# The masked h sums move: from rows stored ready-summed in DRAM to sums formed in place on VectorE in the second phase

## The chip, the cores and the metric

The kernel runs on all 8 cores of one Trainium2 chip. Each core computes 2,048 of the 16,384 rows on its own, with its own copy of the weights; the cores exchange nothing. The time is that of the slowest core, in microseconds (us) on the device, as the median of several executions. Beside it one execution was profiled, and its trace is what is read here.

## The reference, cut to what matters

```python
x = x + layernorm(attn(layernorm(x)))        # attn: two weighted running sums along each row
x = x + layernorm(ffn(layernorm(x)))

def ffn(x, w_gate, w_up, w_down):            # H = 2048, I = 8192
    h = silu(x @ w_gate) * (x @ w_up)
    h_sparse = keep_2_largest_abs_of_4(h)    # "masked h" below
    return h_sparse @ w_down
```

On one core `x` is 2048 x 2048, `w_gate` and `w_up` are 2048 x 8192, `w_down` is 8192 x 2048.

## The kernel before, in words

**First phase.** The rows lie in four groups of 512 (`NG = 4`). The attention part runs first on VectorE and ScalarE, tile by tile of 128 rows, and goes on beside the first matmuls. Then come 64 units, each one row group times 512 columns of I; a unit has 4 slots, and a slot is 32 matmuls of 128x512 (lines L632 and L635) for gate and up. ScalarE applies silu (L997), VectorE multiplies (L786) and, once per unit, forms the mask and the masked h (L790 to L810). SyncE stores the masked h to the DRAM tensor `hsd` (`store_h`, L416 to L420). A slot may start when VectorE has multiplied the slot three before it (L627), so TensorE waits if VectorE is late.

**Second phase.** The product of masked h and `w_down` is done with a seven-product scheme for 2x2 blocks, twice: row groups 0 and 1 (P = 0), then 2 and 3 (P = 1). The seven products run in the order M1, M7, M4, M5, M2, M3, M6, each in four pieces of 64 matmuls (L662); I number the pieces n = 0 to 55, 28 for each P. A piece reads `pa` (128x4096, a sum or a block of masked h, 1 MB) and `pb` (128x8192, a sum or a block of `w_down`, 2 MB). Five of the seven products (all but M4 and M3) want a sum or difference of two blocks of masked h. The results of a product stand in all eight PSUM banks: ScalarE copies them out (L1026) and VectorE adds or subtracts (`add`, L818, L820) and takes statistics (L827). From M5 on, the next product's first matmul in bank i waits for VectorE's `add` of the product before in that bank (`evacuated`, L640 to L653). When four row tiles have all their blocks, `final` (L830 to L848) takes a normalisation step on VectorE with the rows `yb` loaded from DRAM; ScalarE finishes (L1013) and GpSimd issues the stores `out` and the next `yb` load.

**Who forms the sums before.** The `w_down` sums: `sum_w` on VectorE (L747 to L758) in 32 steps from unit 16 to unit 62, two buffers `wf`, stored to `wdc`. The sums of masked h: 16 items in the first phase (`A_ITEMS`). For each, SyncE loads four blocks back from `hsd` into `aw` (`load_aw`, L431), VectorE forms five results (`sum_a`, L760 to L771), and SyncE stores them to `hcd` (`store_aw`, L443). The last item comes after the last unit. In the second phase `pa` is then loaded ready-made from `hcd`.

**The order on the queues.** Everything on SyncE is one list in program order: a wait at its head holds all that stands behind it. `load_pb(n)` and `load_pa(n)` wait until the piece that used the buffer is done (`piece_done`), with five buffers of each. All instructions of VectorE are a list in program order as well.

Of the kernel before, what the change touches and what calls it, by code (L numbers as in the profile page):

```python
# [161 lines left out]
for _q in range(NSLOT):  # L162
# [8 lines left out]
PRODS = 7  # L171
M1, M7, M4, M5, M2, M3, M6 = range(PRODS)
# [3 lines left out]
NPB = 5  # L176

COMB = {M5: 0, M7: 1, M6: 2, M1: 3, M2: 4}

NWI = NCH // 2  # L180
W_UNIT = [16 + 46 * k // (NWI - 1) for k in range(NWI)]
W_AT = {u: k for k, u in enumerate(W_UNIT)}
WSLOT = {M5: 0, M1: 1, M2: 2, M3: 3, M6: 4, M7: 5, M4: 6}

A_ITEMS = [(17, 0, 3), (20, 0, 4), (23, 0, 0), (26, 1, 0), (29, 0, 1), (32, 1, 1),
           (35, 0, 2), (38, 1, 2), (41, 1, 3), (44, 1, 4), (48, 0, 5), (51, 1, 5),
           (55, 0, 6), (58, 1, 6), (63, 0, 7), (NU, 1, 7)]
# [27 lines left out]
def build_core():  # L215
# [12 lines left out]
    hc_d = nc.dram_tensor("hcd", [NP, 5, 2 * NS, 128, 4 * G], BF16, kind="Internal").ap()  # L228
    hs_d = nc.dram_tensor("hsd", [NG, NSP, 128, 4 * G], BF16, kind="Internal").ap()
# [3 lines left out]
    with st:  # L233
# [33 lines left out]
        def AA(name, cols, dt, off):  # L267
# [16 lines left out]
               for i in range(NWP + NE)]  # L284
# [51 lines left out]
        d_wf = [sem(f"d_wf{i}") for i in range(2)]  # L336
# [3 lines left out]
        d_ws = [sem(f"d_ws{i}") for i in range(2)]  # L340
        d_aw = sem("d_aw")
        s_aw = sem("s_aw")
        d_as = sem("d_as")
        d_pb = [sem(f"d_pb{i}") for i in range(NPB)]
        d_pa = [sem(f"d_pa{i}") for i in range(NPB)]
# [48 lines left out]
        def _(y):  # L394
# [295 lines left out]
        def _(v):  # L690
# [159 lines left out]
            for P in range(NP):  # L850
# [20 lines left out]
                for rt in range(4):  # L871
                    final(8 * P + rt)
# [199 lines left out]
```

## Time and profile before

| | us |
|---|---|
| median of 3 executions | 2725.4 (2722.88 to 2729.45) |
| the profiled execution | 2719.84 |
| its slowest core (core 6), first to last instruction | 2718.3 |
| its fastest core | 2707.4 |
| TensorE busy on core 6 | 2556.0 (94%) |
| VectorE busy | 1289.3 (47%) |
| ScalarE busy | 633.8 (23%) |
| DMA traffic | 590.84 MB, mean 217 GB/s |

TensorE is busy 94% of the span. It cannot begin before 113.9 us, since the attention part of the first row group must be done; the rest of its idle time is single waits, which the groups of rows below list. The share of the other engines is an average over stages and says little; what counts is whether one of them is late where TensorE waits.

### The profile page before, as it was taken

To read this page: it belongs to the slowest core of one execution; us is meant where nothing else is said; L and a number is where in the kernel's file an instruction comes from. 1 tells how busy PE (TensorE), PEld (TensorE's weight loads), DVE (VectorE), ACT (ScalarE), POOL (GpSimd) and SP (SyncE) were. 2 spreads that over 40 slices of the span, in tenths; PEclk is the share of its full clock that TensorE was granted. 3 is DMA by queue.
4 is the path that set the end of the run, shared out by engine and by line. 5 is a ranking of instruction groups with operands and counts; after the bars stand their busy time and mean duration, and the time that the engine had idled before them with its cause. 6 is when DMAs were issued, how large, how long until landed. Compare 5 with 4: busy or idle time off the path is not lost.

```text
span 2718.3 us, 30881 instructions; the slowest of 8 cores (2707.4 to 2718.3 us)
## 1 busy us (share of the span) xinstructions
PE 2556.0 (94%) x11793; PEld 1169.8 (43%) x12032; DVE 1289.3 (47%) x1394; ACT 633.8 (23%) x860; POOL 136.2 (5%) x261
## 2 busy tenths in 40 slices
PE   0499999999999999899999999999989999999998
PEld 0244444444444444344444444444434444444443
DVE  7999889354555444545465454554200124200135
ACT  5787776211111111111111111111000001200003
POOL 1011000000000000000000000000000000000001
PEclk9999999999999999999999999999999999999999
DMA  9899767669999999999997887966798668985566
GB/s 196 166 187 201 180 140 135 149 150 231 219 233 222 223 214 227 220 228 214 237 227 163 221 203 209 230 174 183 239 303 292 229 226 283 330 296 230 232 232 217
DMA packets 128496, 590.84 MB, mean 217 GB/s; under 512 B 10208, under 2 KB 10208, under 8 KB 110944
## 3 DMA queue, kind: packets, MB, share of 16 engines
q1 hardware_dynamic: 62160, 386.98, 43.0%
q0 software_dynamic: 37008, 143.15, 32.2%
q10 hardware_dynamic: 29184, 58.72, 9.4%
q8 instruction: 98, 1.61, 0.3%
q14 instruction: 46, 0.38, 0.1%
HBM read 531.67 MB, written 167.77 MB: 257 GB/s over the span
## 4 chain that ended last, share of the span: by engine, by line
PE 78%; DMA 15%; DVE 4%; issue 2%; ACT 1%; SPq 0%; POOL 0%; DVEq 0%; ACTq 0%; POOLq 0%
PE ps L635 28%; PE ps L632 26%; PE ps L662 24%; DMA aw<-hsd 7%; DMA hcd<-ax 5%; DMA yb<-yd 1%; DMA pa<-hcd 1%; DMA bb_s<-bb 1%; DMA out<-ch 1%; DVE S L717 0%; PE ps L610 0%; DMA xt<-x 0%; DVE S L724 0%; DVE S L728 0%; DVE xt L741 0%
## 5 line engine op out<-in xcount | busy, mean ns | idle before, releaser
L635 PE MATMUL ps<-vT,wpk 128*128 128x512 bf16 x4096 | 1555.8, 380 | 9.7 <-ACT vT L966 0.8
L632 PE MATMUL ps<-vT,wpk 128*128 128x512 bf16 x3929 | 1493.3, 380 | 16.8 <-DVE h L786 16.8
L662 PE MATMUL ps<-pb,pa 128*128 128x512 bf16 x3512 | 773.3, 380 | 18.6 <-DMA pa<-hcd 11.7
L632 PEld LDWEIGHTS ps<-vT,wpk 128*128 128x128 bf16 x4096 | 400.8, 98 | 503.3 <-issue 22.6
L635 PEld LDWEIGHTS ps<-vT,wpk 128*128 128x128 bf16 x4096 | 401.1, 98 | 483.2 <-issue 3.4
L662 PEld LDWEIGHTS ps<-pb,pa 128*128 128x128 bf16 x3584 | 351.0, 98 | 440.7 <-issue 19.7
L786 DVE TENSOR_TENSOR h<-sg,ps 128x512 bf16<-128x512 f32 x256 | 175.1, 685 | 650.5 <-ACT sg L997 646.3
L997 ACT ACTIVATE sg<-ps 128x512 f32<-128x512 f32 x256 | 152.4, 596 | 1237.1 <-PE ps L635 1200.4
L818 DVE TENSOR_TENSOR ch<-ch,ps 128x512 f32<-128x512 f32 x64 | 43.8, 684 | 398.3 <-ACT ch L1026 225.6
L559 POOL DMA_DIRECT2D wpk<-gu x208 | 110.0, 534 | 1668.8 <-PE ps L635 1595.2
L1026 ACT COPY ch<-ps 128x512 f32<-128x512 f32 x64 | 36.8, 588 | 366.5 <-PE ps L662 366.5
L610 PE MATMUL ps<-eye_s,vst 128*128 128x128 bf16 x256 | 20.1, 242 | 105.7 <-ACT vst L952 105.7
L810 DVE TENSOR_TENSOR h<-h,habs 128x2048 bf16<-128x2048 bf16 x64 | 78.4, 1225 | 7.0 <-DVE habs L807 0.5
L807 DVE TENSOR_TENSOR habs<-habs,t 128x2048 bf16<-128x2048 bf16 x64 | 78.4, 1225 | 6.7
L846 DVE SCALAR_TENSOR_TENSOR ch<-ch,rz,yb 128x1024 f32<-128x1024 f32 x32 | 39.6, 1280 | 71.7 <-DMA yb<-yd 71.7
L711 DVE TENSOR_TENSOR_SCAN S<-dvc,S 128x2048 f32<-128x2048 f32 x16 | 70.8, 4424 | 1.3
L717 DVE TENSOR_TENSOR_SCAN S<-dvc,u 128x2048 f32<-128x2048 f32 x16 | 70.7, 4418 | 0.2
L764 DVE TENSOR_TENSOR aw<-aw 128x2048 bf16<-128x2048 bf16 x16 | 19.5, 1221 | 100.1 <-DMA aw<-hsd 100.1
L610 PEld LDWEIGHTS ps<-eye_s,vst 128*128 128x128 bf16 x256 | 18.2, 109 | 109.2 <-issue 106.4
L820 DVE TENSOR_TENSOR ch<-ch,ps 128x512 f32<-128x512 f32 x32 | 21.9, 684 | 88.5 <-ACT ch L1026 88.5
L1013 ACT ACTIVATE ch<-ch,nbz 128x1024 f32<-128x1024 f32 x32 | 36.7, 1148 | 98.9 <-DVE ch L846 98.1
L590 POOL DMA_DIRECT2D out<-ch x30 | 15.8, 532 | 757.2 <-ACT ch L1013 755.4
(68 smaller groups left out, 1163.9 us busy)
## 6 DMA issues: line engine op xcount, KB each, us to landing
pb<-wdc SPq DMA_DIRECT2D x56, 2048.0 KB, 10.6
wpk<-gu POOLq DMA_DIRECT2D x208, 512.0 KB, 18.3
wf<-wd SPq DMA_DIRECT2D x32, 2048.0 KB, 19.8
wdc<-wo ACTq DMA_DIRECT2D x32, 1792.0 KB, 35.5
pa<-hcd SPq DMA_DIRECT2D x40, 1024.0 KB, 12.6
hsd<-h SPq DMA_DIRECT2D x64, 512.0 KB, 13.5
aw<-hsd SPq DMA_DIRECT2D x32, 1024.0 KB, 21.0
hcd<-aw SPq DMA_DIRECT2D x16, 1536.0 KB, 25.0
```

Source lines behind the costliest of these rows:

```text
L559: p.dma_start(out=wpk[BUF[n]][:, q * HB:(q + 1) * HB], in_=gu_d[c, :, q * HB:(q + 1) * HB]).then_inc(d_wg[BUF[n]], 16)
L632: t.matmul(gp[q % 3], wp[:, 256 * k:256 * k + 128], mv, start=(k == 0), stop=(k == KT - 1), skip_group_check=True)
L635: mm = t.matmul(pp[q % 3], wp[:, 256 * k + 128:256 * k + 256], mv, start=(k == 0), stop=(k == KT - 1), skip_group_check=True)
L662: mm = t.matmul(bank[i], pa[n % NPB][:, c * G + rt * 128:c * G + rt * 128 + 128], pb[n % NPB][:, c * HD + q * 512:c * HD + q * 512 + 512], ...
L711: v.tensor_tensor_scan(S0[:, :], dvc[:, 0:1].broadcast_to([128, D]), S0[:, :], 0.0, ALU.mult, ALU.add).then_inc(s_att, 1)
L717: v.tensor_tensor_scan(S1[:, :], dvc[:, 1:2].broadcast_to([128, D]), u_[:, :], 0.0, ALU.mult, ALU.add).then_inc(s_att, 1)
L786: v.tensor_tensor(hb[:, r * G:(r + 1) * G], sg[q % 2][:, :], pp[q % 3], ALU.mult).then_inc(s_h, 1)
L807: v.tensor_tensor(h3, h3, t1[:, :].unsqueeze(1).broadcast_to([128, 4, G]), ALU.is_ge).then_inc(s_msk, 1)
L810: v.tensor_tensor(hb[:, :], hb[:, :], habs[:, :], ALU.mult).then_inc(s_hs, 1)
L818: v.tensor_tensor(c, c, bank[i], ALU.add).then_inc(s_za, 1)
L846: v.scalar_tensor_tensor(zc, zc, rz[:, i:i + 1], yb[yi][:, c * HD:(c + 1) * HD], ALU.mult, ALU.add).then_inc(s_o, 1)
L997: s.activation(sg[q % 2][:, :], gp[q % 3], AF.Silu).then_inc(s_silu, 1)
```

## The change

The 16 items in the first phase are gone, with `aw`, `ax`, `hcd`, their loads, sums and stores. `hsd` is laid out so that one load fetches the 128x4096 block of one row group and one half of I for a piece. In the second phase SyncE loads the first operand into `pa` and, for 40 of the 56 pieces, the second into a new buffer `pc` (two of them); `pb` goes from five buffers to four. VectorE forms each sum in place in `pa` (`sum_h`), three pieces ahead (`AHEAD = 3`) in its own list, and TensorE waits for that sum. `steps` places the sums among the adds, and places `final` of the earlier row tiles between them, one after each sum. `wf` and `wo` have three buffers instead of two.

```diff
-NPB = 5
-COMB = {M5: 0, M7: 1, M6: 2, M1: 3, M2: 4}
+AHEAD = 3
+NPB, NPA, NPS = 4, 5, 2
+PARTS = {M1: ((0, 0), (1, 1)), M7: ((0, 1), (1, 1)), M4: ((1, 1), None),
+         M5: ((0, 0), (0, 1)), M2: ((1, 0), (1, 1)), M3: ((0, 0), None),
+         M6: ((1, 0), (0, 0))}
+SUMMED = [n for n in range(NP * NPC) if PARTS[n % NPC // NS][1]]
+SUM_N = {n: c for c, n in enumerate(SUMMED)}
...
-            def load_aw(n):
...
-            def store_aw(n):
...
+            def load_pc(n):
+                c = SUM_N[n]
+                b = c % NPS
+                if c >= NPS:
+                    y.wait_ge(s_pc, c - NPS + 1)
+                else:
+                    y.wait_ge(s_gu, LAST[[NL - 5, NL - 3][c]] + 1)
+                y.dma_start(out=pc[b][:, :], in_=part(n, 1)).then_inc(d_pc[b], 16)
...
             for n in range(NPB, NP * NPC):
                 load_pb(n)
-                load_pa(n)
+                if n + 1 < NP * NPC:
+                    load_pa(n + 1)
+                if n in SUM_N:
+                    load_pc(n)
...
-                        t.wait_ge(d_pa[n % NPB], 16 * (n // NPB + 1))
+                        if n in SUM_N:
+                            t.wait_ge(s_pc, SUM_N[n] + 1)
+                        else:
+                            t.wait_ge(d_pa[n % NPA], 16 * (n // NPA + 1))
...
-            sum_a(NA - 1)
+            for n in range(AHEAD):
+                sum_h(n)
...
+            def sum_h(n):
+                if n not in SUM_N:
+                    return
+                c = SUM_N[n]
+                a, b = pa[n % NPA][:, :], pc[c % NPS][:, :]
+                v.wait_ge(d_pa[n % NPA], 16 * (n // NPA + 1))
+                v.wait_ge(d_pc[c % NPS], 16 * (c // NPS + 1))
+                if n % NPC // NS in (M7, M6):
+                    v.tensor_tensor(a, a, b, ALU.subtract).then_inc(s_pc, 1)
+                else:
+                    v.tensor_tensor(a, a, b, ALU.add).then_inc(s_pc, 1)
...
+            def steps(P, p, k0, k1, tiles=()):
+                for sc in range(k0, k1):
+                    sum_h(P * NPC + p * NS + sc + AHEAD)
+                    if sc < len(tiles):
+                        final(tiles[sc])
...
             for P in range(NP):
+                steps(P, M1, 0, 4, range(8 * P - 4, 8 * P) if P else ())
+                steps(P, M7, 0, 4)
+                steps(P, M4, 0, 4)
                 for i in range(8):
                     v.wait_ge(s_zc, zc_n(P, M4, i))
                     add(P, i, 0, 0, ALU.add)
+                steps(P, M5, 0, 4)
...
-                for rt in range(4):
-                    final(8 * P + rt)
+                steps(P, M6, 0, 4, range(8 * P, 8 * P + 4))
```

**VectorE, from the end of the first phase to the adds of M4.** Before, the last mask (L810) is followed by the last item of the sums (L764 to L771, on `aw`), then the adds of M4, in ScalarE's copies `ch`:

```order
L807 TENSOR_TENSOR habs<-habs,t_70 128x2048 [waits s_msk]
L810 TENSOR_TENSOR h_64<-h_64,habs 128x2048 [waits s_msk]
L764 TENSOR_TENSOR aw<-aw 128x2048 [waits d_aw]
L765 TENSOR_TENSOR ax<-aw 128x2048
L767 TENSOR_TENSOR aw<-aw 128x2048 [waits s_aw]
L769 TENSOR_TENSOR aw<-aw 128x2048 [waits s_aw]
L771 TENSOR_TENSOR aw<-aw 128x2048 [waits s_aw]
```

Now, the last mask is L782, and the sums `pa<-pa,pc` follow: those of pieces 0 to 7, then those of 12, 13 and 14 (products M5), and only then the adds of M4:

```order
L782 TENSOR_TENSOR h_64<-h_64,habs 128x2048 [waits s_msk]
L745 TENSOR_TENSOR pa_81<-pa_81,pc_86 128x4096 [waits d_pa0,d_pc0]
L745 TENSOR_TENSOR pa_82<-pa_82,pc_87 128x4096 [waits d_pa1,d_pc1]
L745 TENSOR_TENSOR pa_83<-pa_83,pc_86 128x4096 [waits d_pa2,d_pc0]
L745 TENSOR_TENSOR pa_84<-pa_84,pc_87 128x4096 [waits d_pa3,d_pc1]
L743 TENSOR_TENSOR pa_85<-pa_85,pc_86 128x4096 [waits d_pa4,d_pc0]
L743 TENSOR_TENSOR pa_81<-pa_81,pc_87 128x4096 [waits d_pa0,d_pc1]
L743 TENSOR_TENSOR pa_82<-pa_82,pc_86 128x4096 [waits d_pa1,d_pc0]
L743 TENSOR_TENSOR pa_83<-pa_83,pc_87 128x4096 [waits d_pa2,d_pc1]
L745 TENSOR_TENSOR pa_83<-pa_83,pc_86 128x4096 [waits d_pa2,d_pc0]
L745 TENSOR_TENSOR pa_84<-pa_84,pc_87 128x4096 [waits d_pa3,d_pc1]
L745 TENSOR_TENSOR pa_85<-pa_85,pc_86 128x4096 [waits d_pa4,d_pc0]
L791 TENSOR_TENSOR ch_100<-ch_100,ps 128x512 [waits s_zc] x2
```

The sum of piece 0 stands behind the last mask, and the sum of piece 14 stands ahead of the adds of M4, whose last piece is 11.

**VectorE, the end of product M6 of P = 0.** Now the last sum of this stretch (piece 30, `pa_81<-pa_81,pc_86`), then `final` of row tile 3 (L807 to L819), then M6's adds (L791) and statistics (L800):

```order
L745 TENSOR_TENSOR pa_81<-pa_81,pc_86 128x4096 [waits d_pa0,d_pc0]
L807 BN_AGGR mvz<-st6z 128x2 [waits s_zs]
L814 SCALAR_TENSOR_TENSOR nbz<-mvz,rz,ncs 128x1 [waits s_rz]
L819 SCALAR_TENSOR_TENSOR ch_103<-ch_103,rz,yb_93 128x1024 [waits d_yb1]
L819 SCALAR_TENSOR_TENSOR ch_111<-ch_111,rz,yb_93 128x1024
L791 TENSOR_TENSOR ch_96<-ch_96,ps 128x512 [waits s_z,s_za]
L800 BN_STATS st6z<-ch_96 128x6 [waits s_za]
```

Before, the four `final` stood ahead of the same adds with no sum between them.

**SyncE, the loads for pieces 12 to 14.** Before, two loads for each piece:

```order
L466 DMA pb_88<-wdc 128x8192 [waits s_z]
L487 DMA pa_83<-hcd 128x2x2048 [waits s_z,d_as]
L466 DMA pb_89<-wdc 128x8192 [waits s_b]
L487 DMA pa_84<-hcd 128x2x2048 [waits s_b,d_as]
L466 DMA pb_90<-wdc 128x8192 [waits s_b]
L487 DMA pa_85<-hcd 128x2x2048 [waits s_b,d_as]
```

Now three: `pb` of piece n, `pa` of piece n + 1, `pc` of piece n:

```order
L431 DMA pb_88<-wdc 128x8192 [waits s_b]
L450 DMA pa_84<-hsd 128x4096 [waits s_b]
L459 DMA pc_86<-hsd 128x4096 [waits s_pc]
L431 DMA pb_89<-wdc 128x8192 [waits s_b]
L450 DMA pa_85<-hsd 128x4096 [waits s_b]
L459 DMA pc_87<-hsd 128x4096 [waits s_pc]
L431 DMA pb_90<-wdc 128x8192 [waits s_b]
L450 DMA pa_81<-hsd 128x4096 [waits s_b]
L459 DMA pc_86<-hsd 128x4096 [waits s_pc]
```

`pb` of piece n now waits for piece n - 4 to be done, and `pc` of the same piece is issued after it.

## Rows read from the trace of the kernel before

**Rows 1.** The page's head: span, and the range over the cores.
```profile
span 2718.3 us, 30881 instructions; the slowest of 8 cores (2707.4 to 2718.3 us)
```
**Rows 2.** TensorE's waits on core 6: total us, times, longest us.
```profile
PE ps L632 <- DVE h L786: 16.8, 3, 10.3
PE ps L662 <- DMA pa<-hcd: 11.7, 1, 11.7
PE ps L662 <- ACT ch L1026: 3.2, 2, 3.0
```
**Rows 3.** Timeline of SyncE's issues in the second phase: start us, us, what.
```profile
2301.39 0.32 SPq L466 DMA_DIRECT2D pb<-wdc  x1
2301.86 0.53 SPq L487 DMA_DIRECT2D pa<-hcd  x1
2315.20 0.32 SPq L466 DMA_DIRECT2D pb<-wdc  x1
```
**Rows 4.** Timeline of TensorE: start us, us, what; starts of both phases, the end.
```profile
113.93 0.63 PE L635 MATMUL ps<-vT,wpk 128*128 128x512 bf16 x1 [0.78 <-ACT vT L966]
...
1914.86 25.41 PE L662 MATMUL ps<-pb,pa 128*128 128x512 bf16 x114
...
2375.40 331.31 PE L662 MATMUL ps<-pb,pa 128*128 128x512 bf16 x1499 [0.22 <-ACT ch L1026]
```
**Rows 5.** The chain that ended last: start us, us, what.
```profile
148.77 0.89 PE ps L610 x16
...
1940.21 27.99 DMA aw<-hsd
...
1978.10 17.53 DMA pa<-hcd
```
**Rows 6.** A stretch behind a wait: busy us of each engine, PEclk, DMA share, GB/s.
```profile
1137.00:1143.00 6.00, 5.78 (x16) 2.16 (x16) 5.38 (x9) 0.28 (x1) 0.00 (x0) 0.58 1.01 247
```
**Rows 7.** Groups by line on VectorE: busy us, mean ns | idle before.
```profile
L796 DVE TENSOR_TENSOR mx<-habs 128x1024 bf16<-128x1024 bf16 x64 | 44.3, 693 | 7.0 <-DVE habs L790 0.5
...
L818 DVE TENSOR_TENSOR ch<-ch,ps 128x512 f32<-128x512 f32 x64 | 43.8, 684 | 398.3 <-ACT ch L1026 225.6 <-PE ps L662 172.7
...
L767 DVE TENSOR_TENSOR aw<-aw 128x2048 bf16<-128x2048 bf16 x16 | 19.6, 1225 | 1.7
```
**Rows 8.** Timeline of VectorE: the last mask of the first phase.
```profile
1921.59 1.23 DVE L810 TENSOR_TENSOR h<-h,habs 128x2048 bf16<-128x2048 bf16 x1
```
**Rows 9.** Tile pa, core 6, 2110 to 2260 us: issue to landing.
```profile
DMA to landing us min/median/max: 12.0/12.6/13.0
```
**Rows 10.** Tile pb, core 6, same stretch: issue to landing.
```profile
DMA to landing us min/median/max: 9.6/10.4/11.0
```
**Rows 11.** Tile pa, core 0, same stretch: issue to landing.
```profile
DMA to landing us min/median/max: 9.7/9.9/10.7
```
**Rows 12.** The stretch 2268 to 2375 us: columns as in rows 6.
```profile
2268.00:2375.00 107.00, 103.56 (x472) 46.83 (x481) 30.81 (x43) 21.00 (x32) 12.63 (x24) 1.00 1.00 325
```
**Rows 13.** Tile pa, core 6, 2268 to 2375 us: issue to landing.
```profile
DMA to landing us min/median/max: 22.1/28.7/34.8
```
**Rows 14.** Timeline of VectorE: parts of one `final`.
```profile
2316.70 0.24 DVE L834 BATCH_NORM_AGGREGATE mvz<-st6z 128x2 f32<-128x24 f32 x1
...
2317.87 2.48 DVE L846 SCALAR_TENSOR_TENSOR ch<-ch,rz,yb 128x1024 f32<-128x1024 f32 x2
```
**Rows 15.** Timeline of ScalarE: the last finish of P = 0, then the copies of M1.
```profile
2370.39 2.34 ACT L1013 ACTIVATE ch<-ch,nbz 128x1024 f32<-128x1024 f32 x2 [13.68 <-DVE ch L846]
2372.64 2.51 ACT L1026 COPY ch<-ps 128x512 f32<-128x512 f32 x5
```
**Rows 16.** Tile yb, core 6, 2640 to 2690 us: issue to landing.
```profile
DMA to landing us min/median/max: 8.3/10.0/15.0
```
**Rows 17.** Timeline of VectorE in the last product: M6's first and last add.
```profile
2682.71 0.69 DVE L818 TENSOR_TENSOR ch<-ch,ps 128x512 f32<-128x512 f32 x1 [1.01 <-PE ps L662]
...
2706.89 0.69 DVE L818 TENSOR_TENSOR ch<-ch,ps 128x512 f32<-128x512 f32 x1 [0.26 <-PE ps L662]
```

More of the change, by code:

```diff
@@ L227, in build_core @@
     wdc_d = nc.dram_tensor("wdc", [PRODS, NS, 128, 8 * HD], BF16, kind="Internal").ap()
[L228 to L229 removed]
+    hs_d = nc.dram_tensor("hsd", [NG, 2, NS, 128, 8 * G], BF16, kind="Internal").ap()
     y_d = nc.dram_tensor("yd", [R, D], F32, kind="Internal").ap()
@@ L335, in build_core @@
         d_hs = [sem(f"d_hs{i}") for i in range(3)]
-        d_wf = [sem(f"d_wf{i}") for i in range(2)]
+        d_wf = [sem(f"d_wf{i}") for i in range(3)]
         s_wv = sem("s_wv")
@@ L339, in build_core @@
         s_wb = sem("s_wb")
[L340 to L343, printed above, removed]
+        d_ws = [sem(f"d_ws{i}") for i in range(3)]
         d_pb = [sem(f"d_pb{i}") for i in range(NPB)]
-        d_pa = [sem(f"d_pa{i}") for i in range(NPB)]
+        d_pa = [sem(f"d_pa{i}") for i in range(NPA)]
+        d_pc = [sem(f"d_pc{i}") for i in range(NPS)]
+        s_pc = sem("s_pc")
         d_yb = [sem(f"d_yb{i}") for i in range(4)]
@@ L466, in load_pb, with part @@
                 y.dma_start(out=pb[b][:, :],
                             in_=wdc_d[WSLOT[p], sc, :, :]).then_inc(d_pb[b], 16)
+            def part(n, j):
+                P, p, sc = n // NPC, n % NPC // NS, n % NS
+                a, half = PARTS[p][j]
+                if P == 0 and p == M1:
+                    hs_stored(y, d_hs, UAT[1, 4 * sc + 3])
+                return hs_d[2 * P + a, half, sc, :, :]
             def load_pa(n):
-                P, p, sc = n // NPC, n % NPC // NS, n % NS
@@ L505, in _ @@
                     if r == 0 and u == W_UNIT[0] - 1:
[L506 to L511 removed]
+                        for k in range(3):
+                            load_wf(k)
+                    if r == 2 and u - 1 in W_AT and W_AT[u - 1] + 3 < NWI:
+                        load_wf(W_AT[u - 1] + 3)
                     if r == 3:
[L513 to L514 removed]
                         if u == NU - 3:
@@ L747, in sum_w @@
             def sum_w(k):
-                v.wait_ge(d_wf[k % 2], 16 * (k // 2 + 1))
-                b22, b11, b12, b21 = (wf[k % 2][:, j * HD:(j + 1) * HD] for j in range(4))
-                o = {p: wo[k % 2][:, j * HD:(j + 1) * HD] for p, j in WSLOT.items()}
+                v.wait_ge(d_wf[k % 3], 16 * (k // 3 + 1))
+                b22, b11, b12, b21 = (wf[k % 3][:, j * HD:(j + 1) * HD] for j in range(4))
+                o = {p: wo[k % 3][:, j * HD:(j + 1) * HD] for p, j in WSLOT.items()}
                 v.tensor_tensor(o[M7], b21, b22, ALU.add)
@@ L780, in _ @@
                         sum_w(W_AT[u])
-                    if r == 2 and u in A_AT:
-                        sum_a(A_AT[u])
                     v.wait_ge(s_silu, q + 1)
@@ L879, in _ @@
                         final(8 * P + 4 + i // 2)
-                if P < NP - 1:
-                    for rt in range(4):
-                        final(8 * P + 4 + rt)
         @block.scalar
@@ L1014, in finish @@
                                  bias=nbz[:, i:i + 1]).then_inc(s_oa, 1)
-            for i in range(2):
-                s.wait_ge(d_ws[i], 16 * NWI // 2)
+            for k in range(NWI - 3, NWI):
+                s.wait_ge(d_ws[k % 3], 16 * (k // 3 + 1))
             for P in range(NP):
```

123 lines of the change are left out of this document (34 added, 89 removed).

## The prediction, made before the changed kernel ran

> **What bounds the kernel now.** I read the range over the cores first, then TensorE's waits, then its timeline, then the chain of work, then VectorE and the DMA landings. Core 6 is the slowest, 2718.3 us [rows 1]; the profiled execution took 2719.84 us, 1.5 us more. TensorE sets the pace. Its waits after the first matmul are 16.8 us on VectorE's h in the first phase, 11.7 us on `pa` loaded from `hcd`, and 3.2 us on ScalarE's copies [rows 2]. What those waits really cost comes from the timeline. A piece of the second phase takes 2315.20 - 2301.39 = 13.81 us, the distance of two `pb` issues [rows 3]. 56 pieces are 773.4 us; the phase runs from 1914.86 to 2375.40 + 331.31 = 2706.7 [rows 4], 791.8 us. So 18.4 us are lost, of which 14.9 are waits. The first phase has 8,192 matmuls, 256 half pieces or 1767.7 us, and 12 transposed tiles of 0.89 us each [rows 5], 10.7 us; it took 1914.9 - 113.9 = 1801.0 [rows 4]. So 22.6 us are lost, 16.8 of them waits. The rest of both losses, 9 us, is the clock: behind the longest of the waits the granted clock of the stretch is 0.58 [rows 6], so part of it ran at 1.2 GHz instead of 2.4. A wait of 5 to 12 us costs about 2 us more in this way. **Without any wait core 6 would take 2718.3 - 18.4 - 22.6 = 2677 us.** That is the most that can be won: 41 us on core 6, 30 on the fastest.
>
> **What goes.** The waits on h and on `pa<-hcd` come from the sums of masked h: the chain runs through `aw<-hsd` and then `pa<-hcd` [rows 5]. VectorE stands in `sum_a` until `aw` has landed, and the h multiply is queued behind. With the items gone, so are these waits, and 75 MB of DMA traffic with them (16 items of 2.1 MB loaded and 2.6 MB stored). The third `wf` buffer removes at most a wait that costs nothing now. I take the whole 41 us off, as I cost every wait of the new kernel anew. Also gone from the first phase: 80 instructions of 1225 ns on VectorE [rows 7], 98 us, none of it on the path outside those waits.
>
> **What a sum costs.** No row shows a 128x4096 sum. In bf16, 128x1024 takes 693 ns and 128x2048 takes 1225 [rows 7]; 532 ns for each further 1024 columns gives 2.3 us. Forty are 92 us, on an engine with room. The price is in where they stand.
>
> **The start of the second phase.** TensorE now needs the sum of piece 0, which stands on VectorE behind the last mask. That ends at 1921.59 + 1.23 = 1922.8 [rows 8], and the sum at 1925.3 with its waits; TensorE is ready at 1914.9 [rows 4]. Its operands have landed by then, as their buffers come free before the last unit. A new wait of 10.4 us, with the clock 12.4.
>
> **The product boundaries.** Loads for piece n are issued when piece n - 4 is done, that is as piece n - 3 starts, in the order `pb`, `pa`, `pc`. In VectorE's list the adds of M4 (last piece 11) stand behind the sum of piece 14, whose loads are issued as piece 11 starts. TensorE needs the first add 13.8 us later. Let L be the time from the issue of `pb` to the landing of `pc`. `pa` is issued 0.5 us after `pb` [rows 3] and lands at 12.6 on core 6 [rows 9], so 13.1 after the issue of `pb`, 2.7 after `pb` itself at 10.4 [rows 10]; on core 0 it is 9.9 + 0.5 = 10.4 [rows 11]. Another 1 MB behind it takes another 2.7 us: L = 15.8 on core 6, 13.1 on core 0. Then sum 2.3, add 0.7 [rows 7], four short waits 0.4. TensorE waits L + 3.4 - 13.8 = L - 10.4: 2.7 to 5.4 us. With L = 14.5, 4.1 us, and 2 for the clock. The same holds at M5 to M2 and M3 to M6, as the sums of pieces 18 and 26 stand ahead of the adds. At M2 to M3 only piece 19's does, which is early. Six boundaries in two P: 6 x 6.1 = 37 us, between 6 x 4 = 24 and 6 x 7.5 = 45. Nothing covers this: each piece brings the same 4.2 MB. I take L between the two cores, since the cores' DMA will be busy for more of the time: 3.15 MB a piece become 4.2, or 304 GB/s where 325 is what the stretch with the DMA share at 1.00 moved [rows 12].
>
> The Trainium skill speaks against this size: "DMA: Bandwidth & Descriptors", section "Anatomy of one DMA", fits the time of a DMA issued by GpSimd as about 2.0 us plus bytes / 436 GB/s. By the Trainium skill's formula L would be 11.6 us, an estimate, a boundary would cost 1.2 us, and the six about 7. The rows of `pb` disagree: 2.1 MB would land in 6.8 us and took 10.4 [rows 10].
>
> **Between M6 of P = 0 and M1 of P = 1.** The adds of M6 now stand behind the sum of piece 30 and behind `final` of tile 3, which takes 1.2 us to its long instructions and 2.5 for them [rows 14]. The wait is L + 2.3 + 3.7 + 1.1 - 13.8 = L - 6.7. Here `out` and `yb` of one tile, 2.1 MB on another queue, come with each piece, so that 6.3 MB meet a rate of 325 GB/s [rows 12]: 19 us for a piece of 13.8, and the loads run late step by step; before, `pa` lands there at a median of 28.7 us [rows 13]. For L = 14 the wait is 7 us, for L = 27 it is 20; I take 14.
>
> **Between M1 and M7 of P = 1.** Tiles 4 to 7 are now finished one after each sum of M7's pieces, the last one behind the sum of piece 34. ScalarE finishes tile 7 before it copies M1's bank 0: 2372.64 - 2370.39 = 2.3 us, and 0.6 for the copy [rows 15], and M7 waits for that copy. L + 2.3 + 1.2 + 1.3 + 2.3 + 1.0 - 13.8 = L - 5.7: 8 to 21 us, I take 15. This replaces the 3 us of now. Clock for both: 4.
>
> **The tail.** In the last product the adds of M6 stand behind four `final`, these behind the sum of piece 55 and behind M3's adds, which are late already. The first `final` ends about 17 us into M6 instead of 5; the third and fourth need `yb` loads issued after the first and second, 10 to 15 us each [rows 16]. The first add of M6, at 2682.7 now, comes 9 us later against TensorE, and from there to the last add at 2706.9 [rows 17] VectorE has 6.4 us of work in each 6.9 of TensorE's, so it makes up 2. 7 us, from 0 to 12.
>
> **The sum.** 2677 + 12.4 + 37 + 14 + 15 + 4 + 7 = 2766 for the span, 2768 for a profiled execution: 48 above 2719.84. The median of the three runs stands 5.6 above the profiled one; half of that may be stray waits that go. I forecast 2771.
>
> **Rivals.**
>
> *The loads land early enough: faster.* The losses are 12.4 + 6(L - 10.4) + (L - 6.7) + (L - 5.7), plus clock and tail. With L = 12 and 4 us for those they are 38, against 41 won; below that the kernel is faster. At L = 11.5 it takes 2677 + 12.4 + 7 + 5 + 6 + 6 = 2713, about 2718 for the median. For it: core 0's `pa` lands at 10.4, so the further 1 MB would have to land in 1.1. Against it: between the landings of `pb` and `pa` core 6 has 2.7 us for 1 MB [rows 9, 10]. 6 in 100; within 0.2% 4 in 100. The Trainium skill's formula, above, puts L at this point.
>
> *The DMA engines become the bound.* The second phase has 56 x 3.15 + 40 x 1.05 + 34 = 252 MB. At 325 GB/s that is 775 us, as long as its matmuls; if all 8 cores together get only 285, 884 us, against 774 + 90 of my sum, and TensorE waits for `pb` in mid-product. About 2800. For it: 1.00 DMA share at 325 GB/s [rows 12] with less traffic. Against: 304 GB/s is needed in most products, and in M4 and M3 only 228. 13 in 100.
>
> *The first phase keeps its waits.* SyncE still stands at a wait for the store of `wdc` before each `wf` load, with `store_h` behind. Then 10 to 20 us come back: 2785. Against: TensorE's waits of this phase all sit behind loads of `aw`. 7 in 100.
>
> **How the numbers follow.** My forecast has 70 in 100 and by itself reaches from 2745 (L = 13 everywhere, no tail) to 2800 (L = 15.8, and 20 us at the two output boundaries). The range 2738 to 2808 takes in most of the DMA case and of the third. Faster by more than 0.2%, about what a measurement of this kernel can tell from no change: 0.06; within it 0.04; slower 0.90.
>
> **What would show it.** Right: no wait of TensorE on h; one of about 10 us before the first piece, on VectorE's sum; three waits of 3 to 5 us in each P at the start of M5, M2 and M6, on VectorE's add, and two longer ones at M1 and M7 of P = 1; `pc` landing 14 to 16 us after `pb`'s issue. Wrong: waits in mid-product on `pb`, or a sum done before the last piece of a product ends.

## The result, and the profile after

The changed kernel takes **2795.56 us** (median of four executions, 2793.53 to 2797.12), the kernel before 2725.4 (2722.88 to 2729.45) in the same comparison: a ratio of 1.0255 (1.0235 to 1.0275). The forecast was 2771, the range 2738 to 2808. So it is slower, as forecast, by 70 us where 46 were forecast. Some executions, of the kernel before too, run some per cent longer with a lower granted clock on one die, and the medians and ratios here leave them out. The profiled execution took 2795.17 us; its slowest core is core 3, 2792.7 us. Against the 2766 of my sum that is 26.7 us more, and the views below say where they lie.

The head of the page and two of the cores (us from the first to the last instruction, mean granted TensorE clock); they answer to [rows 1]:

```profile
span 2792.7 us, 31006 instructions; the slowest of 8 cores (2774.0 to 2792.7 us)
...
DMA packets 107375, 557.27 MB, mean 200 GB/s; under 512 B 9568, under 2 KB 9568, under 8 KB 77536
...
core 3: 2792.7 us, clock 0.981
core 4: 2774.0 us, clock 0.985
```

TensorE's waits on core 3 (us in total, times, longest), which answer to [rows 2]; the first row, 105.3 us, is the attention part ahead of the first matmuls and is there in both kernels:

```profile
PE ps L581 <- ACT vst L934: 105.3, 4, 50.4
PE ps L633 <- DVE ch L791: 42.5, 5, 23.0
PE ps L633 <- ACT ch L1008: 24.8, 1, 24.8
PE ps L633 <- DVE pa L745: 10.2, 1, 10.2
PE ps L633 <- DVE ch L793: 8.0, 2, 5.1
```

There is no wait on h and none on a load any more; DMA traffic is down from 590.84 to 557.27 MB. In their place stand nine waits of the second phase, 85.5 us in all, eight of them at product boundaries: L791 and L793 are the adds, L1008 ScalarE's copies, L745 the sum. The nine lie where the prediction put them. Four of them in the timeline of TensorE (start us, us, what; in brackets the idle time before and what ended it): piece 0, then the first pieces of M5, of M1 of P = 1 and of M7 of P = 1.

```profile
1909.25 1.01 PE L633 MATMUL ps<-pb,pa 128*128 128x512 bf16 x2 [10.24 <-DVE pa L745]
...
2085.48 10.83 PE L633 MATMUL ps<-pb,pa 128*128 128x512 bf16 x41 [7.43 <-DVE ch L791]
...
2345.86 4.31 PE L633 MATMUL ps<-pb,pa 128*128 128x512 bf16 x13 [22.99 <-DVE ch L791]
...
2427.40 3.14 PE L633 MATMUL ps<-pb,pa 128*128 128x512 bf16 x7 [24.78 <-ACT ch L1008]
```

**What the adds were waiting for.** First SyncE's issues for piece 14 at 2064 us and for piece 30 at 2309 us (start us, us, what), in the form of [rows 3]. Each group is `pb` and `pc` of that piece and `pa` of the next one:

```profile
2064.32 0.32 SPq L431 DMA_DIRECT2D pb<-wdc  x1
2064.73 0.38 SPq L450 DMA_DIRECT2D pa<-hsd  x1
2065.20 0.38 SPq L459 DMA_DIRECT2D pc<-hsd  x1
...
2309.13 0.32 SPq L431 DMA_DIRECT2D pb<-wdc  x1
2309.54 0.45 SPq L450 DMA_DIRECT2D pa<-hsd  x1
2310.09 1.28 SPq L459 DMA_DIRECT2D pc<-hsd  x1
```

Then VectorE's timeline, with the sums of pieces 14 and 30 and what is queued behind each:

```profile
2082.45 2.29 DVE L745 TENSOR_TENSOR pa<-pa,pc 128x4096 bf16<-128x4096 bf16 x1 [12.68 <-DMA pc<-hsd]
2084.66 4.86 DVE L791 TENSOR_TENSOR ch<-ch,ps 128x512 f32<-128x512 f32 x8
...
2339.26 2.29 DVE L745 TENSOR_TENSOR pa<-pa,pc 128x4096 bf16<-128x4096 bf16 x1 [13.02 <-DMA pc<-hsd]
2341.47 0.26 DVE L807 BATCH_NORM_AGGREGATE mvz<-st6z 128x2 f32<-128x24 f32 x1
2342.51 0.22 DVE L814 SCALAR_TENSOR_TENSOR nbz<-mvz,rz,ncs 128x1 f32<-128x1 f32 x1 [0.79 <-ACT rz L988]
2342.64 2.47 DVE L819 SCALAR_TENSOR_TENSOR ch<-ch,rz,yb 128x1024 f32<-128x1024 f32 x2
2345.04 0.68 DVE L791 TENSOR_TENSOR ch<-ch,ps 128x512 f32<-128x512 f32 x1
```

Piece 14's sum starts as `pc` lands, 18.1 us after `pb`'s issue (2082.45 - 2064.32); the adds of M4 come after it, and TensorE goes on at 2085.48. Piece 30's starts 30.1 us after the issue (2339.26 - 2309.13); `final` of tile 3 follows, then M6's add. In both cases VectorE had stood idle for some 13 us with the adds behind it in its list. The sum takes 2.29 us, where I had worked out 2.3.

In the stretch with `out` and `yb` the DMA engines are busy for 0.92 of the time, the second row here (columns as in rows 6; the first row is a short stretch of the first phase, for its PEclk of 0.82, which is needed further down):

```profile
374.00:390.00 16.00, 16.00 (x75) 7.29 (x74) 15.27 (x17) 7.94 (x11) 0.03 (x1) 0.82 1.03 164
...
2262.00:2430.00 168.00, 117.33 (x519) 51.85 (x520) 63.15 (x73) 26.85 (x40) 12.64 (x24) 0.85 0.92 303
```

Before, the stretch moved 325 GB/s [rows 12] and TensorE was busy in 103.6 of 107 us; now it is busy in 117 of 168. That the full DMA engines are what makes L, the time from `pb`'s issue to `pc`'s landing, so long there is shown by the third experiment.

**The tail.** VectorE's timeline in the last product: two `final` wait for `yb`, the first add of M6 follows, and the last add is at 2781.34 (they answer to [rows 16, 17]).

```profile
2748.01 2.48 DVE L819 SCALAR_TENSOR_TENSOR ch<-ch,rz,yb 128x1024 f32<-128x1024 f32 x2 [7.82 <-DMA yb<-yd]
...
2755.08 2.48 DVE L819 SCALAR_TENSOR_TENSOR ch<-ch,rz,yb 128x1024 f32<-128x1024 f32 x2 [2.55 <-DMA yb<-yd]
...
2757.48 0.68 DVE L791 TENSOR_TENSOR ch<-ch,ps 128x512 f32<-128x512 f32 x1
...
2781.34 0.67 DVE L791 TENSOR_TENSOR ch<-ch,ps 128x512 f32<-128x512 f32 x1
```

The matmuls end at 2774.4. The last add is 7.0 us behind that, before it was 0.2 behind (2706.89 against 2706.7, [rows 4, 17]): 6.8 us of tail, 7 forecast. (On the eight cores of this run the tail is 3.3 to 8.5 us.)

**The theory**, then: a boundary costs L less a constant, since the sum of a piece three ahead stands on VectorE in front of adds that TensorE needs; L is about 15 us where only the loads run and 26 to 31 where the outputs run too. **One rival**, of bytes: the extra traffic alone costs the time, wherever the sums stand. **The other**, of the list: the longer list on VectorE alone costs it, whatever the loads do. (In the expectations quoted below the letters stand for the theories of that run alone.)

### The profile page after: what moved, and what is told of

Read it like the earlier page. It is cut to its first block, busy times and chain, and to the rows that moved or that the text cites. A ratio compares the mean times of both kernels' runs of the same rounds, so it can differ in the third digit from the quotient of the medians.

```text
span 2792.7 us, 30767 instructions; the slowest of 8 cores (2774.0 to 2792.7 us)
## 1 busy us (share of the span) xinstructions
PE 2571.8 (92%) x11793; PEld 1174.7 (42%) x12032; DVE 1280.2 (46%) x1354; ACT 634.2 (23%) x860; POOL 136.6 (5%) x261
## 2 busy tenths in 40 slices
DMA packets 107375, 557.27 MB, mean 200 GB/s; under 512 B 9568, under 2 KB 9568, under 8 KB 77536
## 4 chain that ended last, share of the span: by engine, by line
PE 86%; DMA 6%; DVE 3%; issue 3%; ACT 1%; SPq 0%; POOL 0%; DVEq 0%; ACTq 0%; POOLq 0%
PE ps L606 33%; PE ps L603 30%; PE ps L633 22%; DMA pc<-hsd 5%; DMA yb<-yd 1%; DVE S L691 1%; DMA out<-ch 1%; PE ps L581 0%; DMA xt<-x 0%; DVE ch L791 0%; ACT ch L995 0%; DVE ch L819 0%; DVE S L702 0%; DVE S L679 0%; DVE S L698 0%
## 5 line engine op out<-in xcount | busy, mean ns | idle before, releaser
L633 PE MATMUL ps<-pb,pa 128*128 128x512 bf16 x3512 | 788.6, 385 | 89.2 <-DVE ch L791 41.3
L745 DVE TENSOR_TENSOR pa<-pa,pc 128x4096 bf16<-128x4096 bf16 x24 | 54.9, 2291 | 349.4 <-DMA pc<-hsd 349.4
L743 DVE TENSOR_TENSOR pa<-pa,pc 128x4096 bf16<-128x4096 bf16 x16 | 36.7, 2291 | 195.3 <-DMA pc<-hsd 195.2
L1008 ACT COPY ch<-ps 128x512 f32<-128x512 f32 x64 | 36.7, 588 | 380.1 <-PE ps L633 380.1
L581 PE MATMUL ps<-eye_s,vst 128*128 128x128 bf16 x256 | 20.3, 243 | 105.9 <-ACT vst L934 105.9
L782 DVE TENSOR_TENSOR h<-h,habs 128x2048 bf16<-128x2048 bf16 x64 | 78.4, 1225 | 7.0 <-DVE habs L779 0.5
L791 DVE TENSOR_TENSOR ch<-ch,ps 128x512 f32<-128x512 f32 x64 | 42.0, 673 | 65.0 <-PE ps L633 65.0
L762 DVE TENSOR_SCALAR habs<-h 128x2048 uint16<-128x2048 uint16 x64 | 44.4, 694 | 7.1 <-DVE h L758 0.5
## 6 DMA issues: line engine op xcount, KB each, us to landing
wdc<-wo ACTq DMA_DIRECT2D x32, 1792.0 KB, 24.6
pa<-hsd SPq DMA_DIRECT2D x56, 1024.0 KB, 12.4
```

Of the source, the lines that this page charges most:

```text
L633: mm = t.matmul(bank[i], pa[n % NPA][:, c * G + rt * 128:c * G + rt * 128 + 128], pb[n % NPB][:, c * HD + q * 512:c * HD + q * 512 + 512], ...
L745: v.tensor_tensor(a, a, b, ALU.add).then_inc(s_pc, 1)
L762: v.tensor_scalar(habs.bitcast(U16)[:, :], hb.bitcast(U16)[:, :], 0x7FFF, None, ALU.bitwise_and).then_inc(s_msk, 1)
L782: v.tensor_tensor(hb[:, :], hb[:, :], habs[:, :], ALU.mult).then_inc(s_hs, 1)
```

## The experiments

Each ratio is against the kernel before, on the same chip in the same comparison.

**The sums two pieces ahead instead of three.**

```diff
-AHEAD = 3
+AHEAD = 2
```

> The changed kernel with AHEAD = 2 instead of 3: each sum stands one piece later in VectorE's list, so the adds of M4, M5 and M3 stand behind sums of pieces 13, 17 and 25, whose loads are issued a whole piece (13.8 us) earlier than those of 14, 18 and 26. Loads, bytes and queues are the same. Theory (the order of VectorE's list makes the waits; a wait is the time from pb's issue to pc's landing, less 10.4 us): the six waits of 3 to 7 us at M5, M2 and M6 are gone, with their clock 6 x 6.5 = 39 us; the wait at M1 of P = 1, 23 us, becomes 23 - 13.8 = 9 or nothing, and that at M7, 25 us, becomes 5 to 11. Span about 2793 - 39 - 18 - 18 = 2718, between 2705 and 2735. Rival (the DMA engines are the bound, and the order only says where TensorE waits): the same 85 us of waits come back as waits for pb, or for the sums, in mid-product; span within 15 us of 2793. The wait of 10.2 us before the first piece stays by both.

Measured: 2737.73 us, ratio 1.0041 (1.0026 to 1.0056). TensorE's waits of the slowest core, 4:

```profile
PE ps L633 <- ACT ch L1008: 24.1, 2, 23.9
PE ps L633 <- DVE pa L745: 10.2, 1, 10.2
PE ps L633 <- DVE ch L791: 9.7, 1, 9.7
```

One number gives back some 58 us. The six boundary waits are gone, with the same bytes loaded and the same number of instructions on VectorE: neither rival explains them. The wait at M1 of P = 1 fell to 9.7, as expected; the one at M7 was to fall to 5 to 11 and stays at 23.9, so the span of 2736.1 lies just beyond the expected 2705 to 2735. There TensorE no longer stops for long at M1, and the loads get later still: the DMA share of core 4 is 1.00 at 312 GB/s from 2280 to 2400 us, and the L of piece 33, whose sum is now the one in front, is 43.6 us. One piece more of lead makes the wait L - 5.7 - 13.8 = L - 19.5 = 24.1. The stretch on core 4, columns as in rows 6:

```profile
2280.00:2400.00 120.00, 85.68 (x368) 37.70 (x374) 40.72 (x46) 20.65 (x32) 9.48 (x18) 0.84 1.00 312
```

**The second operand ahead of the other two loads.**

```diff
             for n in range(NPB, NP * NPC):
+                if n in SUM_N:
+                    load_pc(n)
                 load_pb(n)
                 if n + 1 < NP * NPC:
                     load_pa(n + 1)
-                if n in SUM_N:
-                    load_pc(n)
```

> The changed kernel with the three loads of a piece issued in the order pc, pb, pa instead of pb, pa, pc; VectorE's list is as in the changed kernel. Without pb's wait ahead of it, pc of a piece is issued as soon as its buffer is free, up to a piece earlier. Theory of the order: the sum is no longer late, the six boundary waits go (39 us with the clock), and the two long ones shrink by more than half; span 2705 to 2735, as with AHEAD = 2. Rival (DMA engines the bound): the bytes are the same, TensorE waits for pb or pa instead, span within 15 us of 2793.

Measured: the two executions that can be compared took 2733.46 and 2735.11 us; there are too few for an interval. The edit does more than turn an order round. `pc` of piece n waits for an old sum, long done, and no longer stands behind `pb` of piece n, which waits for TensorE. So it goes out a whole piece earlier, right behind `pa` of the same piece: the `pc` of piece 14 is issued at 2046.92 on core 3 and lands 16.5 us later, at 2063.4, where `pb` of piece 14 is issued at 2059.85. TensorE's waits on its slowest core:

```profile
PE ps L633 <- ACT ch L1008: 25.4, 1, 25.4
PE ps L633 <- DVE pa L745: 10.2, 1, 10.2
PE ps L633 <- DVE ch L791: 8.5, 1, 8.5
```

The six waits go by a second way, which leaves `AHEAD` and VectorE's list as they were. What counts is when `pc` lands against the add, as the theory says. Of the two long waits, which were to shrink by more than half, only that at M1 did, to 8.5; the one at M7 stays at 25.4, as in the first experiment.

**Small outputs.** Of the rows `out` of tiles 0 to 7 only 64 of each 1024 columns are stored, and of the `yb` of tiles 2 to 7 only 64 columns are loaded; the rest of them is not moved, so the output is not the reference's.

```diff
-                p.dma_start(out=yb[b][:, :],
-                            in_=y_d[i * 128:i * 128 + 128, :]).then_inc(d_yb[b], 16)
+                k = 64 if 2 <= i < 8 else D
+                p.dma_start(out=yb[b][:, 0:k],
+                            in_=y_d[i * 128:i * 128 + 128, 0:k]).then_inc(d_yb[b], 16)
...
+                        k = 64 if i < 8 else HD
```

> The changed kernel, but of the row tiles 0 to 7 only the first 64 of each 1024 columns are stored to out, and of the rows yb of tiles 2 to 7 only the first 64 columns are loaded: about 15 MB of the traffic beside the loads of M6 of P = 0 and M1 of P = 1 is left out, nothing else. VectorE's and ScalarE's work is the same. Theory (out and yb stretch the time from pb's issue to pc's landing from 15 to 18 us to 30 us there): this time falls to 15 to 17 us, and the waits before M1 and M7 of P = 1 fall from 23 and 25 us to 8 to 10 and 9 to 11; span about 2793 - 30 - 4 of clock = 2759. Rival (it is the chain of final steps on VectorE and ScalarE, whatever the DMAs do): these waits stay at 20 us or more, span over 2780. The other waits stay by both.

Measured: 2766.04 us, ratio 1.0138 (1.0121 to 1.0154). The two output boundaries in TensorE's timeline on the slowest core, 2:

```profile
2326.95 57.17 PE L635 MATMUL ps<-pb,pa 128*128 128x512 bf16 x251 [7.41 <-DVE ch L793]
2394.35 2.72 PE L635 MATMUL ps<-pb,pa 128*128 128x512 bf16 x6 [10.23 <-ACT ch L1010]
```

23 and 25 us became 7.4 and 10.2, with VectorE's list untouched; the other six stay at 3 to 7.5. That is 30 us of waits less, and by the ratios some 32 us of time: what the outputs cost here, through L. The expected span was 2759, the measured one is 2765.0.

**The sum of piece 0 between the h multiplies of the last unit.**

```diff
                 for r in range(4):
...
+                    if r == 2 and u == NU - 1:
+                        sum_h(0)
...
-            for n in range(AHEAD):
+            for n in range(1, AHEAD):
```

> The changed kernel with the sum of piece 0 placed between two h multiplies of the last unit instead of behind its mask; nothing else is moved. Theory: the wait of 10.2 us before the first piece goes, with about 2 us of clock, span 2780 to 2783. Rival 1: the piece then waits for something else that lies behind the last unit (pb of piece 0, the PSUM banks), and less than 4 us are won. Rival 2: the later pieces' waits take it back, since DMAs of the start have less time: less than 6 us won.

Measured: 2783.78 us, ratio 1.0205 (1.0188 to 1.0222); the 10.2 us at the start are gone, a wait of 0.3 to 2.9 us before piece 2 appears on seven of the cores, the rest stays. TensorE's waits on the slowest core:

```profile
PE ps L633 <- DVE ch L793: 39.8, 5, 23.9
PE ps L633 <- ACT ch L1010: 23.7, 2, 23.5
...
PE ps L633 <- DVE pa L745: 2.7, 1, 2.7
```

**Two ahead and small outputs together.** The edits of the first and third experiment.

> AHEAD = 2 and the small outputs together: of the row tiles 0 to 7 only the first 64 of each 1024 columns are stored to out, and of yb of tiles 2 to 7 only 64 columns are loaded. With AHEAD = 2 alone three waits are left: 10.2 us before the first piece, 6 to 10 at M1 and 21 to 25 at M7 of P = 1. Theory (those two are the DMA engines' in that stretch, 6.3 MB for each piece at about 325 GB/s): both go, only the 10.2 us are left; span about 2731 - 33 - 4 of clock = 2694, between 2688 and 2702. Rival (the chain from sum to final to ScalarE's finish to its copy sets them, with full or small transfers): 10 us or more is left before M7, span over 2705.

Measured: 2698.20 us, ratio 0.990 (0.983 to 0.997). In the list of TensorE's waits one is left in the second phase:

```profile
PE ps L635 <- DVE pa L747: 10.2, 1, 10.2
```

Six of its cores end at 2690.2 to 2696.1 us. My sum with the six boundary terms and the two output terms at zero is 2677 + 12.4 + 7 = 2696, but the tail is not 7 us here: the last add is 0.2 to 2.8 us behind the matmuls. With the start, its clock (2 to 3 us) and the tail taken off, 2678 to 2681 us are left on the six cores. So the base of 2677 was low by 1 to 4 us, and the 41 us taken off hold but for that. Cores 4 and 5 took 2720.4 and 2718.8, since their first phase was 28 us longer at a lower granted clock (below); the three other executions compared, of the same kernel, took 2696.94 to 2699.13 us.

**The kernel before with four buffers, and the same with the extra load.** The first only goes from five `pa` and `pb` to four. The second also loads 1 MB of `hsd` into buffers that nobody reads, for each piece of a summed product from piece 4 on: 36 loads, where the changed kernel has 40.

```diff
-NPB = 5
+NPB = 4
```

```diff
                 load_pb(n)
                 load_pa(n)
+                if n % NPC // NS in COMB:
...
+                    y.dma_start(out=px[nx % 2].rearrange("p (s c) -> p s c", s=2),
```

> A control for the next kernel: the kernel before with four buffers of pa and of pb instead of five, nothing else. Within 0.3% of the kernel before if the fifth buffers are not needed; the stretch of the outputs around the start of P = 1, where pa lands 22 to 35 us after its issue against 41 us of lookahead left, could show a wait of a few us.

> The kernel before with four buffers of pa and pb, and with one more load of 1 MB for each piece of a summed product (pieces 4 to 55, into two buffers that nobody reads), issued behind pb and pa as pc is in the changed kernel: the changed kernel's DMA traffic of the second phase without its sums and without its order on VectorE. Theory (order makes the six waits, bytes make the two long ones): no wait at M5, M2 and M6 in either P; at M7 of P = 1, where a tile then takes 19 us instead of 17, a wait of 15 to 20 us instead of 0 to 3; at M1 none or a few. About 2728 + 17 + 3 = 2748, between 2738 and 2760. Rival (the extra bytes alone slow the whole second phase): waits on pa or pb in mid-product, over 2770.

Measured: four buffers 2725.28 us, ratio 1.0014 (0.9978 to 1.005), which is no difference; with the extra load 2747.31, ratio 1.0094 (1.0058 to 1.0129). In the second one no wait on VectorE or ScalarE is left in the second phase, but there are waits on `pa<-hcd` at the start of pieces. Two of the four in TensorE's timeline on the slowest core, 4:

```profile
1984.32 361.74 PE L675 MATMUL ps<-pb,pa 128*128 128x512 bf16 x1664 [16.41 <-DMA pa<-hcd]
...
2374.05 16.09 PE L675 MATMUL ps<-pb,pa 128*128 128x512 bf16 x64 [12.34 <-DMA pa<-hcd]
```

The first is the wait near the start, there with four buffers alone too (15.6 us); the others, of 1.7, 12.3 and 7.2 us, come one piece after another between 2347 and 2398 us, just where the outputs run. I had expected one wait of 15 to 20 us at M7; the sum is near that, the place is not one boundary. So the extra bytes by themselves cost 0.8% through that one stretch, and nothing in the six quiet boundaries. The rival of bytes is right for the output stretch and wrong for the rest.

**Half of the second operand.** After the first two, only the left half of `pc` is loaded; the right half is an old operand's, so the output is not the reference's.

```diff
-                y.dma_start(out=pc[b][:, :], in_=part(n, 1)).then_inc(d_pc[b], 16)
+                k = 8 * G if c < NPS else 4 * G
+                y.dma_start(out=pc[b][:, 0:k], in_=part(n, 1)[:, 0:k]).then_inc(d_pc[b], 16)
```

> The changed kernel, but the second operand of each sum after the first two is loaded by half (the left 2048 of 4096 columns, 0.5 MB instead of 1 MB); the sums themselves stay 4096 columns wide, so nothing else moves, and the output is not the reference's (the right half of those operands is an old one). Per piece of a summed product 3.7 MB instead of 4.2, with the outputs 5.8 instead of 6.3. Theory A (each wait is the time L from the issue of pb to the landing of pc, less a constant): in the quiet stretches 0.5 MB at the pace of 2.7 us per MB is 1.3 us less of L, so the six waits at M5, M2 and M6 go from 3 to 7.5 us to 2 to 6, 8 us in all; in the stretch with outputs 0.5 MB less for each of about 8 pieces at 325 GB/s is 1.6 us a piece, up to 10 us of L at each of the two output boundaries, 23 and 25 us down to 13 to 17. Together about 2770. Rival B (the list of waits on VectorE alone costs this, whatever is loaded): the same as the changed kernel, 2794, since the order of the instructions is the same.

Measured: 2774.55 us, ratio 1.0189 (1.0162 to 1.0217). The order of instructions is the changed kernel's, so the rival of the list is out: fewer bytes alone gave back 18 us by the ratios (14 against the next kernel, measured in the same comparison), and TensorE's waits in the second phase fell from 85.5 (changed kernel, core 3) to 70.2 us (core 0). TensorE's timeline on the slowest core, 0:

```profile
2333.26 57.87 PE L634 MATMUL ps<-pb,pa 128*128 128x512 bf16 x256 [20.31 <-DVE ch L792]
...
2411.91 8.37 PE L634 MATMUL ps<-pb,pa 128*128 128x512 bf16 x27 [20.79 <-ACT ch L1009]
```

The two output waits fell to 20.3 and 20.8, not to the 13 to 17 expected. I had let the bytes saved add up over eight pieces. But L here is 27.4 and 26.7 us, 1.4 to 3.8 less than on core 0 with the whole `pc` (29.3 and 28.1 in the changed kernel, 31.2 and 29.6 with two `wf` buffers): VectorE performs a `final`, and so releases an `out`, only after each sum, so that TensorE, loads and outputs keep step with each other, and the lateness doesn't pile up freely. That reading is argued; the lesser size of the fall is measured.

**Two buffers for the wd sums.** The changed kernel with `wf` and `wo` back at two.

```diff
-        wf = [AA(f"wf{i}", 4 * HD, F32, R1 + 20480 * i) for i in range(3)]
-        wo = [AA(f"wo{i}", PRODS * HD, BF16, R1 + 20480 * i + 6144) for i in range(3)]
+        wf = [AA(f"wf{i}", 4 * HD, F32, R1 + 20480 * i) for i in range(2)]
+        wo = [AA(f"wo{i}", PRODS * HD, BF16, R1 + 20480 * i + 6144) for i in range(2)]
...
-        d_wf = [sem(f"d_wf{i}") for i in range(3)]
+        d_wf = [sem(f"d_wf{i}") for i in range(2)]
```

> The changed kernel with two buffers for the wd sums instead of three, the one part of the change that has not been taken apart. Theory: the third buffer covered no wait, so the time is the same as the changed kernel's, 2795 within 3 us, and TensorE has no wait on h in the first phase. Rival (without the third buffer SyncE stands at the wait for the store of wdc before each load of wf, the store of the masked h behind it, and h comes late): waits on h of 10 to 17 us in all in the first phase, 2805 to 2812.

Measured: 2787.45 and 2790.05 us in the two executions that can be compared, ratio 1.0242 (1.0207 to 1.0277), waits on h 0.3 us. That overlaps the changed kernel's ratio: the third buffer buys nothing that can be measured. TensorE's waits:

```profile
PE ps L633 <- DVE ch L791: 41.0, 5, 23.3
PE ps L633 <- ACT ch L1008: 23.6, 1, 23.6
...
PE ps L603 <- DVE h L758: 0.3, 1, 0.3
```

**A version that beats both.** Two pieces ahead, the sum of piece 0 early, and `final` of tiles 6 and 7 moved from M1 to M7 of P = 1, on VectorE and ScalarE, behind ScalarE's copies of M1.

```diff
-                steps(P, M1, 0, 4, range(8 * P - 4, 8 * P) if P else ())
-                steps(P, M7, 0, 4)
+                steps(P, M1, 0, 4, range(8 * P - 4, 8 * P - 2) if P else ())
+                steps(P, M7, 0, 4, range(8 * P - 2, 8 * P) if P else ())
...
+                    if P and p == M1:
+                        for i in range(8 * P - 2, 8 * P):
+                            rsqrt_z(i)
+                            finish(i)
-                for i in range(8 * P, 8 * P + 8):
+                for i in range(8 * P, 8 * P + (6 if P < NP - 1 else 8)):
```

> A version that could beat both: AHEAD = 2, the sum of piece 0 between two h multiplies of the last unit, and the last steps of tiles 6 and 7 moved from M1 to M7 of P = 1 on VectorE and ScalarE (ScalarE copies M1's banks ahead of them). Theory: from AHEAD = 2 alone, 2737.7, the first wait's 11 us go, as they went from the changed kernel, and of the 33 us at M1 and M7 about half, as twelve pieces and not eight now carry the 16.8 MB of out and yb and the loads may run later by what the buffers hold: 2737.7 - 11 - 15 = 2712, between 2700 and 2722. Rival (moving tiles later only moves the wait to M7's end, where ScalarE's copies need their buffers stored): 2722 to 2735.

Measured: 2708.66 us, ratio 0.9944 (0.9921 to 0.9966), against the kernel before, so 0.6% faster; its waits on the slowest core, 4:

```profile
PE ps L633 <- DVE ch L793: 8.8, 1, 8.8
PE ps L633 <- ACT ch L1010: 6.3, 1, 6.3
PE ps L633 <- DVE pa L743: 3.0, 1, 3.0
PE ps L633 <- DVE pa L745: 1.7, 1, 1.7
```

**The same, with the `final` spread further:** three in M6, three in M1, two in M7.

```diff
-                steps(P, M1, 0, 4, range(8 * P - 4, 8 * P - 2) if P else ())
+                steps(P, M1, 0, 4, range(8 * P - 5, 8 * P - 2) if P else ())
...
-                steps(P, M6, 0, 4, range(8 * P, 8 * P + 4))
+                steps(P, M6, 0, 4, range(8 * P, 8 * P + (4 if P == NP - 1 else 3)))
```

> The version of the first batches' remedies (the sums two pieces ahead, the sum of piece 0 ahead of the last mask, the finals of tiles 6 and 7 moved into M7 of P = 1), with the finals spread further: tiles 0 to 2 in M6, 3 to 5 in M1, 6 and 7 in M7. Theory: its one large wait left, 6 to 9 us at the start of M1 of P = 1, comes from the finals of tiles 2 and 3 with the sum between them ahead of M6's adds, so it goes to 0 to 2 us with one final fewer there; the one at the end of M7, 4 to 8 us, stays. About 2703, against 2709 for the version before it. Rival (the wait is due to late loads in the output stretch, and moves with the outputs): the wait of M1 goes to M7 instead, 2709.

Measured: 2708.0 us, ratio 0.9947 (0.9926 to 0.9967), the same as the version before it. The wait at M1 shrank to 2.3 to 2.8 us on cores 0, 3 and 5 and 5.2 on the slowest, but there are waits of 1.7 to 4.1 us on a sum in M7, and the one behind M7 is 5 to 7. The expected 2703 did not come: the lateness of the loads in this stretch moved on to the next boundary, as the rival said.

## Why the prediction came out as it did

The prediction had the sign, the places and the mechanism; one term of its sum was mis-sized, and it makes up 18.8 of the 26.7 us.

- **The base of 2677** held within 4 us on the cores with a full clock in the first phase (2678 to 2681 in the fifth experiment). On core 3 of the changed kernel the first phase took 7.5 us more than the sum had it, of which two stretches of 15.1 us at a granted clock of 0.81 make up 5.7; the first matmul came 0.8 earlier. Together +6.7.
- **The start:** 10.4 us forecast, 10.2 measured.
- **The six boundaries:** 4.1 us each forecast, measured 7.4, 5.1, 5.0, 3.6, 2.9 and 3.5, or 27.5 against 24.6. The formula L - 10.4 held: 18.0 on core 3 at M5 gives 7.6. On core 3 L was 13.5 to 18 where I took 14.5 from core 6's `pb` and `pa` [rows 9, 10] and core 0's [rows 11].
- **The two output boundaries** are the step that failed: 14 + 15 = 29 us forecast, 47.8 measured, +18.8. The upper end of each range (20 and 21) was passed as well. The formulas were right, L was not: I took 20.7 at both, the middle between a quiet stretch and 27, while the stretch gives 26 to 31 on the eight cores.

The measured waits against the formulas, with the L of that core (issue of `pb` to landing of `pc`, pieces 30 and 34):

| kernel, core | L of piece 30 | L - 6.7 | measured | L of piece 34 | L - 5.7 | measured |
|---|---|---|---|---|---|---|
| changed, 3 | 30.0 | 23.3 | 23.0 | 30.7 | 25.0 | 24.8 |
| changed, 2 | 26.1 | 19.4 | 19.0 | 29.1 | 23.4 | 23.2 |
| half of `pc`, 0 | 27.4 | 20.7 | 20.3 | 26.7 | 21.0 | 20.8 |
| small outputs, 3 | 14.4 | 7.7 | 7.3 | 14.6 | 8.9 | 8.7 |
| small outputs, 2 | 14.5 | 7.8 | 7.4 | 16.2 | 10.5 | 10.2 |

The row that should have settled L was there. Before, `pa` lands there at a median of 28.7 us and at most 34.8 with 5.25 MB a piece [rows 13]. With 6.3 MB it could hardly be below that, yet I averaged it with a quiet stretch because I thought of the lateness as growing from nothing.

- **The clock** behind the waits: 18 us allowed, about 16.5 measured, -1.5: what the second phase of core 3 took beyond its pieces and waits. **The tail:** 6.8 against 7 on core 3, which is partly luck, as the cores range from 3.3 to 8.5.

18.8 + 2.9 + 6.7 - 0.2 - 1.5 - 0.2 = 26.5 of the 26.7 us.

Of the rivals, *the loads land early enough* needed L of 12 or less; no core of the changed kernel had it. By the Trainium skill's formula for a DMA issued by GpSimd ("DMA: Bandwidth & Descriptors", section "Anatomy of one DMA") L would be 11.6 us, an estimate; the trace disagrees for SyncE's loads here, with 13.5 to 18 in the quiet stretches and 26 to 31 in the other. *The DMA engines become the bound* is right for one stretch of some 168 us, and wrong as I put it: nowhere does the changed kernel wait for `pb` in mid-product. *The first phase keeps its waits* is out: no wait on h with three buffers, 0.3 us with two. What I did not see at all is that the cost hangs on one constant, so that the change with `AHEAD = 2`, the first sum early and a better spread would be 0.6% faster than the kernel before.

## What to carry to other kernels

When work moves from a load to a sum on an engine with a list in program order, ask at each place which landing the sum waits for and what stands behind it: the engine was busy 46% of the span and still cost 85 us, and moving the sums one piece nearer to their use gave back 58. Where a stretch already runs at the DMA rate, take the latency of a load from that stretch, and count the bytes of it: 4.2 MB of loads and 2.1 MB of outputs in 13.8 us would want 456 GB/s where 325 are to be had. There an earlier load (`pc` first) or a later sum (`AHEAD = 2`) left a wait of 24 to 25 us at M7; with the outputs spread over more pieces as well it was 6.3.

## What was not expected of the hardware

In the first phase some cores were granted a clock of 0.81 for a while, with TensorE busy all through it. In the changed kernel's profile all four cores of one die had two stretches of 15.1 us, at 130 and 374 us (0.82 from 374 to 390 on core 3, above). In the kernel with two ahead and small outputs two cores had one of 161 us. That is neither of the two levels of 1.2 and 2.4 GHz, and it is no mean of them either as far as the trace resolves it: single microseconds in the middle of these stretches read 0.81 or 0.82 as well. The long stretch on core 5 and one behind it, columns as in rows 6:

```profile
120.00:281.00 161.00, 161.00 (x663) 69.14 (x662) 126.93 (x99) 106.53 (x136) 16.86 (x32) 0.81 0.87 164
300.00:400.00 100.00, 100.00 (x489) 46.32 (x488) 89.75 (x71) 77.71 (x98) 8.44 (x16) 1.00 0.67 143
```

That cost those cores some 28 us, more than most of the differences studied here. No run of mine brought it about or took it away, so its cause stays open. Read the span and the clock of every core before you explain a few us.
